# Graph attention with residual and norm: one transfer for the first half of xT, gated opening loads, 11 warm-up matmuls, new engine orders

### Which function is being tuned?

```python
# per graph: x (128 x 384), adj (128 x 128), 12 heads of 32
q, k = x @ Wq.T, x @ Wk.T                    # split into heads
v = x @ Wv.T + bv
a = einsum(q, k) * 384 ** -0.5 + adj         # one adj for all heads
a = where(all(a == 0, axis=-1), -inf, a)     # dead rows
a = nan_to_num(softmax(a, axis=-1))
o = einsum(a, v) @ Wo.T + bo
out = layernorm(x + o)
```

### What does the change do?

The first half of xT is loaded by one transfer and converted by one instruction each for its high and its low part. The first weights are issued ahead of it. Weights part 2 is issued when part 0 has landed, the second half of xT when part 1 has, and part 4 when the first half of xT has. There are 11 warm-up matmuls for 8. The tables of the PSUM banks and the orders on all five engines are new; among other things the scores of graph 0 follow the first projection of group 1, where they had followed the sixth. Operations and their sizes are otherwise the same.

```diff
-WARM_UP = 8
+WARM_UP = 11
...
-QK_BANK = ((3, 2, 3, 1, 3, 2), (3, 2, 3, 2, 1, 3), (3, 1, 2, 1, 2, 3), (3, 2, 0, 2, 3, 2),
-    (2, 0, 2, 3, 2, 0))
+QK_BANK = ((3, 2, 3, 2, 3, 2), (3, 3, 2, 1, 0, 2), (0, 2, 0, 2, 1, 2), (2, 3, 2, 3, 2, 3),
+    (2, 1, 2, 1, 2, 1))
...
         @block.sync
             def load_weights(part):
...
+                if part == 2:
+                    sp.wait_ge(w_loaded[0], 16)
+                if part == 4:
+                    sp.wait_ge(xT_loaded[0], 16)
...
-            def load_first_xT(c):
-                sp.dma_start(xT_raw[:, 0, c, :], xT[0, 0, :, c, :]).then_inc(first_loaded[c], 16)
-
             def load_xT(q, h):
                 if q > 0:
                     sp.wait_ge(*lo_ready(q - 1, h))
+                elif h == 1:
+                    sp.wait_ge(w_loaded[1], 16)
                 sp.dma_start(xT_raw[:, h, :, :], xT[q, h, :, :, :]).then_inc(xT_loaded[h], 16)
...
-            load_first_xT(0); load_weights(0); load_first_xT(1); load_first_xT(2)
+            load_weights(0); load_xT(0, 0)
             for k in range(1, 6):
                 load_weights(k)
             load_xT(0, 1); load_adj(0); load_biases(); load_weights(6); load_xT(1, 0); load_xT(1, 1)
...
         @block.tensor
-                if group > 0:
-                    pe.wait_ge(*hi_ready(q, last_half))
-                for c in range(CHUNKS):
-                    if group == 0:
-                        pe.wait_ge(first_hi_done, c + 1)
+                pe.wait_ge(xT_hi_done, HALVES * q + last_half + 1)
+                for c in range(CHUNKS):
...
             for k in range(0, 6):
                 project_qk(0, k)
-            for k in range(0, 6):
-                project_qk(1, k)
-            scores(0); project_v(0); project_qk(2, 0); scores(1); project_qk(2, 1); project_qk(2, 2)
-            scores(2)
+            project_qk(1, 0); scores(0)
+            for k in range(1, 5):
+                project_qk(1, k)
+            scores(1); project_qk(1, 5)
+            for k in range(0, 4):
+                project_qk(2, k)
+            scores(2); project_qk(2, 4); project_qk(2, 5); scores(3); project_v(0); project_v(1)
...
         @block.scalar
-            keep_first_hi(0); keep_w_hi(0); keep_first_hi(1); keep_first_hi(2); keep_w_hi(1)
-            keep_w_hi(2); keep_qk(0, 0); keep_w_hi(3); keep_w_hi(4); keep_qk(0, 1); keep_w_hi(5)
-            keep_qk(0, 2); keep_xT_hi(0, 1)
+            keep_w_hi(0); keep_xT_hi(0, 0)
+            for k in range(1, 4):
+                keep_w_hi(k)
+            keep_qk(0, 0); keep_w_hi(4); keep_qk(0, 1); keep_w_hi(5); keep_qk(0, 2); keep_xT_hi(0, 1)
...
         @block.vector
-            first_lo_chunk(0); keep_w_lo(0); first_lo_chunk(1); first_lo_chunk(2)
+            keep_w_lo(0); first_lo(0)
             for k in range(1, 6):
                 keep_w_lo(k)
-            first_lo(1); keep_w_lo(6); keep_bias_lo()
-            for r in range(0, 4):
-                bias_row(0, r)
-            sum_row(0, 0); sum_row(0, 1)
+            first_lo(1); bias_row(0, 0); bias_row(0, 1); keep_w_lo(6); bias_row(0, 2); bias_row(0, 3)
+            sum_row(0, 0)
...
```

More of the change, by code:

```diff
@@ L48 @@
 T_COLS = BLOCKS * 2 * HEADS * BLOCK
-QK_BANK = ((3, 2, 3, 1, 3, 2), (3, 2, 3, 2, 1, 3), (3, 1, 2, 1, 2, 3), (3, 2, 0, 2, 3, 2),
-    (2, 0, 2, 3, 2, 0))
[L52 to L55, removed]
+QK_BANK = ((3, 2, 3, 2, 3, 2), (3, 3, 2, 1, 0, 2), (0, 2, 0, 2, 1, 2), (2, 3, 2, 3, 2, 3),
+    (2, 1, 2, 1, 2, 1))
+V_BANK = (1, 2, 2, 1, 3, 3, 2, 3, 2, 1, 0, 1, 2, 3, 2, 2)
+O_BANK = (0, 2, 3, 1, 3, 2, 1, 0, 0, 1, 0, 1, 1, 3, 2, 3)
+Y_BANK = (2, 2, 3, 1, 0, 2, 1, 2, 0, 2, 1, 2, 2, 3, 1, 3)
+PT_BANK = ((1, 3, 0, 1), (1, 0, 3, 2))
 def attention_kernel(nc, x, xT, adj, wqk, wv, wo, biases, out):
@@ L258, in _ @@
                 load_x(k)
[L259 to L264, removed]
+            load_xT(2, 0); load_xT(2, 1); move_graph(0); load_adj(2); move_graph(1); load_x(4)
+            load_xT(3, 0); load_xT(3, 1); move(1); load_adj(3); move(2); load_x(5); store(0); load_x(6)
+            store(1); store(2); move(3); load_x(7); load_x(8); store(3); move(4); load_x(9); load_x(10)
+            store(4); move(5); load_x(11)
             for k in range(5, 8):
                 store(k)
-            load_x(11); move(6); store(8); load_x(12); load_x(13); store(9); store(10); load_x(14)
-            load_x(15)
-            for k in range(11, 16):
+            load_x(12); move(6)
+            for k in range(13, 16):
+                load_x(k)
+            for k in range(8, 16):
                 store(k)
@@ L295, in project_qk @@
                                      stop=False)
-                if group > 0:
-                    pe.wait_ge(*lo_ready(q, last_half))
+                pe.wait_ge(*lo_ready(q, last_half))
                 for c in range(CHUNKS):
-                    if group == 0:
-                        pe.wait_ge(first_lo_done, c + 1)
                     last = nc.tensor.matmul(bank, w_hi[:, part_cols(n, c)], xT_lo[q % 2][:, halves, c, :],
@@ L312, in project_v @@
                 nc.tensor.matmul(bank[:, 0:HIDDEN], ones[:, :], bias_rows[:, 0:HIDDEN], start=True, stop=False)
-                pe.wait_ge(*hi_ready(q, half))
+                pe.wait_ge(xT_hi_done, HALVES * q + half + 1)
                 for c in range(CHUNKS):
@@ L395, in _ @@
                 project_qk(0, k)
-            for k in range(0, 6):
-                project_qk(1, k)
-            scores(0); project_v(0); project_qk(2, 0); scores(1); project_qk(2, 1); project_qk(2, 2)
-            scores(2)
[L400 to L415, removed]
-                transpose_probs(14, k)
-            transpose_probs(15, 0); transpose_probs(15, 1); attend(12); attend(13)
-            transpose_probs(15, 2); transpose_probs(15, 3); project_out(12); project_out(13); attend(14)
@@ L419, in _ @@
-            attend(15); project_out(14); project_out(15)
+            project_qk(1, 0); scores(0)
[5 more added lines that the diff above has]
+            scores(2); project_qk(2, 4); project_qk(2, 5); scores(3); project_v(0); project_v(1)
+            scores(4); project_v(2); project_v(3); scores(5); attend(0); project_v(4); project_out(0)
+            scores(6); project_qk(3, 0); project_qk(3, 1); scores(7)
@@ new lines, in _ @@
+            for k in range(2, 6):
+                project_qk(3, k)
+            attend(1); scores(8); project_v(5); project_out(1); scores(9); attend(2); project_v(6)
+            project_out(2); attend(3); scores(10); project_v(7); project_out(3); attend(4); attend(5)
+            scores(11); project_out(4)
+            for k in range(0, 6):
+                project_qk(4, k)
+            project_out(5); scores(12); attend(6); attend(7); project_v(8); project_out(6)
+            project_out(7); scores(13)
@@ new lines, in _ @@
+            for k in range(9, 12):
+                project_v(k)
+            scores(14); attend(8); attend(9); project_v(12); project_out(8); project_out(9); scores(15)
+            attend(10); attend(11); project_v(13); project_v(14); project_out(10); project_out(11)
+            for k in range(0, 4):
+                transpose_probs(14, k)
+            project_v(15)
+            for k in range(0, 4):
+                transpose_probs(15, k)
+            attend(12); attend(13); project_out(12); project_out(13); attend(14); attend(15)
@@ L421, in _ @@
+            project_out(14); project_out(15)
         @block.scalar
         def _(act):
-            def keep_first_hi(c):
-                act.wait_ge(first_loaded[c], 16)
-                nc.scalar.activation(xT_hi[0][:, 0, c, :], xT_raw[:, 0, c, :], ACT.Copy).then_inc(first_hi_done, 1)
             def keep_xT_hi(q, h):
-                act.wait_ge(xT_loaded[h], 16 * (q + h))
+                act.wait_ge(xT_loaded[h], 16 * (q + 1))
                 if q >= 2:
@@ L497, in _ @@
                 keep_qk(0, k)
[L498 to L501, removed]
-            for r in range(0, 4):
-                exp_row(2, r)
-            for k in range(3, 6):
-                keep_qk(2, k)
@@ L506, in _ @@
-            keep_v(1); keep_v(2); exp_row(3, 0); exp_row(3, 1); keep_xT_hi(2, 0); keep_xT_hi(2, 1)
-            keep_v(3); exp_row(3, 2); exp_row(3, 3); keep_v(4); keep_oT_hi(0)
-            for r in range(0, 4):
-                exp_row(4, r)
[L510 to L514, removed]
+            keep_qk(1, 0); keep_w_hi(6); exp_row(0, 0); keep_bias_hi(); keep_xT_hi(1, 0)
@@ new lines, in _ @@
+            keep_xT_hi(1, 1)
+            for k in range(1, 5):
+                keep_qk(1, k)
+            exp_row(0, 1); exp_row(0, 2); keep_qk(1, 5); exp_row(0, 3); keep_qk(2, 0); exp_row(1, 0)
+            keep_qk(2, 1); keep_w_hi(7)
+            for r in range(1, 4):
+                exp_row(1, r)
+            keep_qk(2, 2); keep_qk(2, 3); exp_row(2, 0); exp_row(2, 1); keep_qk(2, 4); exp_row(2, 2)
+            exp_row(2, 3); keep_qk(2, 5); keep_v(0); keep_v(1)
+            for r in range(0, 4):
```

(155 more changed lines are left out.)

41 lines of the change are left out of this document (3 added, 38 removed).

### Where does the old version spend its time?

One profiled execution on the slowest core, in us unless ns is written; L12 is line 12 of the kernel. 1 busy time (PEld: TensorE's weight loads), 2 busy tenths in 40 slices (PEclk: granted clock), 3 DMA queues, 4 the chain that ended last, 5 costly groups with the idle time before them and its releaser, 6 DMA issues.

```text
span 158.8 us, 4688 instructions; the slowest of 8 cores (156.1 to 158.8 us)
## 1 busy us (share of the span) xinstructions
PE 147.8 (93%) x1390; PEld 127.9 (81%) x1390; DVE 123.1 (78%) x573; ACT 127.7 (80%) x490; POOL 109.0 (69%) x129
## 2 busy tenths in 40 slices
PE   7499999999999999999999999999999999969950
PEld 6199998778898787888998778899898978959840
DVE  1263057869699999978989989989999979864870
ACT  5265497999869999999999969988989938975421
POOL 4000039996999999699499999699298948970421
PEclk9999999999999999999999999999999999999998
DMA  4786996301223235466977866366486587579122
GB/s 103 188 265 219 211 259 184 99 4 47 77 74 85 74 79 123 115 152 188 282 197 178 253 146 150 129 161 160 111 224 144 138 238 195 132 163 293 52 91 99
DMA packets 13948, 24.16 MB, mean 152 GB/s; under 512 B 2914, under 2 KB 9186, under 8 KB 13924
## 3 DMA queue, kind: packets, MB, share of 16 engines
q1 hardware_dynamic: 13924, 23.87, 56.5%
HBM read 9.71 MB, written 3.15 MB: 81 GB/s over the span
## 4 chain that ended last, share of the span: by engine, by line
PE 57%; SPq 28%; DMA 6%; DVE 3%; issue 3%; ACT 1%; POOL 0%; POOLq 0%; DVEq 0%
SPq L236 19%; PE turn_bank L290 11%; PE turn_bank L294 10%; PE turn_bank L301 10%; PE score_bank L332 6%; SPq L245 6%; PE turn_bank L366 4%; DMA xT_raw<-xT_dram 3%; PE turn_bank L382 3%; PE turn_bank L386 3%; PE turn_bank L383 3%; DMA pT<-staging 3%; PE turn_bank L316 2%; PE turn_bank L317 2%; PE turn_bank L320 2%
## 5 line engine op out<-in xcount | busy, mean ns | idle before, releaser
L465 ACT ACTIVATE probs<-neg_a,fold 128x128 f32<-128x128 f32 x192 | 74.4, 396 | 2.7 <-DVE fold L580 2.3
L764 POOL TENSOR_TENSOR probs<-probs,row_scale 128x768 f32<-128x768 f32 x31 | 45.3, 1473 | 3.1 <-DVE row_scale L615 1.8
L580 DVE CUSTOM_DVE_ANT_0 neg_a<-score_bank,adj_sb 128x128 f32<-128x128 f32 x192 | 42.8, 282 | 4.3 <-PE score_bank L332 3.7
L465 ACT ACTIVATION_READ_ACCUMULATOR probs<-neg_a,fold 128x1 f32 x192 | 37.5, 195 | 0.0
L743 POOL TENSOR_TENSOR fold<-neg_a 128x384 f32<-128x384 f32 x32 | 32.3, 1021 | 2.8 <-DVE fold L580 2.8
L634 DVE STREAM_TRANSPOSE staging<-probs 128x768 f32<-128x768 f32 x28 | 27.0, 969 | 1.4 <-POOL probs L764 1.1
L290 PE MATMUL turn_bank<-xT_hi,w_hi 128*128 128x512 f32 (+1 forms) x90 | 24.5, 379 | 2.3 <-ACT xT_hi L425 2.3
L732 POOL TENSOR_TENSOR xT_lo<-xT_raw,xT_hi 128x768 fp32r<-128x768 f32 x6 | 11.3, 1908 | 19.9 <-ACT xT_hi L432 19.9
L301 PE MATMUL turn_bank<-xT_lo,w_hi 128*128 128x512 f32 (+1 forms) x90 | 22.8, 364 | 0.0
L294 PE MATMUL turn_bank<-xT_hi,w_lo 128*128 128x512 f32 (+1 forms) x90 | 22.8, 364 | 0.0
L290 PEld LDWEIGHTS turn_bank<-xT_hi,w_hi 128*128 128x128 f32 x90 | 16.1, 206 | 5.8 <-ACT xT_hi L425 3.0
(11 more groups left out here) (55 smaller groups left out, 248.3 us busy)
## 6 DMA issues: line engine op xcount, KB each, us to landing
pT<-staging SPq DMA_DIRECT2D x96, 96.0 KB, 2.3
x_sb<-x_dram SPq DMA_DIRECT2D x16, 192.0 KB, 4.0
out_dram<-y_sb SPq DMA_DIRECT2D x16, 192.0 KB, 2.2
xT_raw<-xT_dram SPq DMA_DIRECT2D x7, 384.0 KB, 4.2
pT<-staging SPq DMA_DIRECT2D x32, 48.0 KB, 2.0
staging<-wqk_dram SPq DMA_DIRECT2D x6, 192.0 KB, 6.0
adj_sb<-adj_dram SPq DMA_DIRECT2D x4, 256.0 KB, 7.0
staging<-wv_dram SPq DMA_DIRECT2D x1, 576.0 KB, 3.8
```

Of the source, the lines that this page charges most:

```text
L465: last = nc.scalar.activation(probs[t % PROB_BUFS][:, u, :], neg_a[t % NEG_BUFS][:, u, :], ACT.Exp, bias=fold[t % NEG_BUFS][:, u, N // 2:N ...
L580: last = nc.vector.tensor_tensor_reduce(out=neg_a[t % NEG_BUFS][:, u, :], in0=score_bank[:, r, c * N:(c + 1) * N], in1=adj_sb[q % 2][:, b, ...
L764: nc.gpsimd.tensor_tensor(probs[t % PROB_BUFS][:, u, :], probs[t % PROB_BUFS][:, u, :], row_scale[t % 2][:, u].unsqueeze(2).broadcast_to([ ...
```

### How fast was the old version?

| | before |
|---|---|
| measured time, median of 3 (lowest, highest) | 160.47 us (160.22 to 160.71) |
| profiled execution: time / span of the slowest core | 160.69 us / 158.8 us |
| PE busy (TensorE matmuls) | 147.8 us, 93% |
| PEld busy (weight loads) | 127.9 us, 81% |
| ACT busy (ScalarE) | 127.7 us, 80% |
| DVE busy (VectorE) | 123.1 us, 78% |
| POOL busy (GpSimd) | 109.0 us, 69% |
| chain that ended last, by engine | PE 57%, SyncE's queue 28%, DMA 6%, DVE 3% |

### What happened to the run time?

The kernel now needs 1.4% less time.

| | before | after |
|---|---|---|
| measured median | 160.59 us (4 runs, 160.22 to 161.37) | 158.81 us (4 runs, 158.14 to 158.92) |
| profiled execution: time / span of the slowest core | 160.69 / 158.8 us | 158.14 / 156.0 us |

The ratio is 0.986, with a 95% interval of 0.982 to 0.990: faster by 1.4%, or about 2.3 us. The same pair was timed once more later: 158.92 us (6 runs) beside 160.63 us (11 runs), ratio 0.990 (0.986 to 0.994), about 1.6 us. So the change gives 1.6 to 2.3 us. The forecast was 157.0 us, a gain of 3.5 us.

What follows compares the result with a forecast made beforehand. The prediction took TensorE to bound the kernel almost everywhere, with VectorE nearly full too. From 160.5 us it took 1.2 us for the earlier projection and 2.3 us for faster matmuls: 157.0 us, range 155.2 to 159.8 us.

Steps and rivals of the forecast that it cites:

- The clock gives 2.3 us: Opening projections: unbroken TensorE activity brings faster matmuls sooner; ten groups from 0.64 to 0.35 us give 2.9 us, 2.3 taken.
- no gap ahead of the projections: Opening on TensorE: eleven warm-up matmuls end at 6.2 us, xT is converted about 6.3 us, so no idle time.
- The projection starts 1.2 us sooner, and that lies on the path: Opening: first projection starts 1.5 us sooner, less 0.3 us for two early matmuls; counts fully, as TensorE hardly waits afterwards.
- A head start absorbs small flaws of the new orders: After the opening: earlier first scores give VectorE and ScalarE a head start that should absorb small flaws; no size given.
- The slower case: Mid-kernel: one badly placed bank or residual makes TensorE wait 5 us in all, about 162 us; chance of slower 0.14.

### Why was the prediction right on the direction and too large in size?

**The main cause** of the faster kernel is the three more warm-up matmuls. With WARM_UP raised from 8 to 11 in the old kernel, and nothing else, the time fell to 0.990 of before (0.986 to 0.994), about 1.6 us of the 1.6 to 2.3 us that the whole change gives. With WARM_UP put back to 8 in the new kernel, and nothing else, the time was 0.999 of before (0.995 to 1.003). What the three matmuls do is bring TensorE's clock up from its lower level (1.2 GHz) to its upper one (2.4 GHz) before the real work, or as it starts. With eight, the clock first rose on six of the eight cores only at 9.9 to 14.0 us, well into the real matmuls; with eleven it rose on all eight cores by 6.7 us. On two cores it had risen by 4.3 us and fell again after idle time, with eight and with eleven alike. Groups of three matmuls at the slow rate (0.64 us for 0.35 us) went from 5.75 per core to 1.1 when the three were added to the old kernel: 4.6 x 0.29 = 1.3 us by traces taken in two sessions. Whether it is the longer activity or the shorter idle time behind it that brings the clock up was not tried apart, as adding matmuls changes both.

**"The clock gives 2.3 us": right mechanism, mis-sized.** The prediction counted ten groups of three matmuls at 0.64 us on the one core that the page shows, set their worth at 2.9 us and took 2.3 us. That unbroken activity brings the fast matmuls sooner was right. But that core was the worst of the eight: nine groups lay wholly at the slow rate there, while the eight cores had 4, 4, 3, 7, 9, 6, 8 and 5. Mending the worst core alone could give 1.0 us at most, as its span was 158.8 us and the next core's 157.8 us. And TensorE was expected to have no gap ahead of the projections: it had one of 0.69 us on the profiled core and 2.12 us on another, and two cores of the new kernel still drop to the slow rate. Measured with the three matmuls alone: 1.6 us.

**"The projection starts 1.2 us sooner, and that lies on the path": the step that failed.** The start came nearly as forecast, at 6.49 us for 7.83 us on the profiled core, and xT was converted at 6.34 us where 6.3 us had been estimated. But new waits came behind it. TensorE, full from 8 to 24 us before, is idle for 1.78 us of them after. ScalarE, whose order puts the second half of xT ahead of emptying two banks, waits 1.33 us for that transfer until 12.54 us, and TensorE waits for the bank. The scores of graph 1 wait 0.64 us for VectorE at 22 us, as VectorE computes the low part of the V weights, 1.82 us long, in the middle of its work on graph 0. That TensorE hardly waited in the old trace had been carried over to new orders with a faster TensorE; it held for mid-kernel only. That each of these waits costs time at the end is read from the trace and was not tried by moving an instruction. What was run is the loads: with the old three transfers, no gates, the new orders and 11 warm-up matmuls the kernel takes 158.13 us, beside 158.92 us for the new kernel, with overlapping intervals (0.983 to 0.992 and 0.986 to 0.994). So the one transfer and the gates give nothing that these runs resolve. In the old orders, the new loads added to 11 warm-up matmuls gave 0.992 for 0.990, again no gain, although the single profiles of the two show the first scores 0.9 us and the last matmul 0.8 us earlier (means of the eight cores). A gain of a few tenths of a per cent from the loads stays possible within the intervals.

**"A head start absorbs small flaws of the new orders".** The first scores do come earlier, at 16.05 us for 23.23 us on the profiled core. The orders by themselves are worth nothing measurable: with the old opening the kernel with the new orders took 1.002 of before (0.998 to 1.006). With 11 warm-up matmuls the new orders gave 0.986 to 0.990 against 0.990 and 0.992 for the old ones; whether they add a few tenths of a per cent there stays open.

**The slower case** that was named, 5 us of new waits in mid-kernel, did not come: from 45 to 95 us TensorE is busy 49.70 us, against 49.66 us before.

The Trainium skill, "TensorE: Matmul & The Clock Gate", section "Part 1: The HAM clock gate", says that the array's clock is gated to half or passed in full by how busy the engine has been of late, and that the point of change varies from run to run. The traces here agree: two rates, 0.64 and 0.35 us for the same three matmuls, with zero to nine slow groups for the same program on different cores, here the new orders with the old loads and eight warm-up matmuls.

### What carries over to other kernels?

Look at whether the clock has risen by the end of the warm-up matmuls, on every core and by the spacing of the matmuls; a clock shown as 1.00 can stand for a stretch without a record. Where it has not, add warm-up matmuls into the idle time ahead of the first real one before touching the loads: here three more, one constant, gave most of what the change of loads, orders and warm-up gave together. Count the slow matmuls on every core and not only on the slowest, since a gain read from the worst core is too large when the others lie close behind. When the opening gets faster, read the next waits anew, as the same order can leave the engine that bounds the kernel waiting for a transfer that used to be early enough.

### What did the runs show of the hardware that was not expected?

The clock can stay at its lower level long into the real work. In the old kernel TensorE ran eight warm-up matmuls back to back from 0.98 to 4.76 us, had gaps of about 1.1 and 1.2 us up to 7.83 us on core 4, and was busy without a gap from there; the full clock came at 14.0 us.

The clock can also fall after the idle time is over: in the new kernel with 8 warm-up matmuls TensorE was idle for 1.57 us until 6.30 us on the slowest core, worked fast until about 8.0 us, and then ran at a granted clock of 0.50 until about 11.4 us, busy all of 8 to 11 us. Core 4 shows the same after an idle time of 2.03 us. So the cost of an idle gap is not always seen at its end.

On one of the chips all cores had stretches of 5 to 15 us at a granted clock of 0.81, in all four kernels profiled there. The window of 20 to 24 us in the old orders with the new opening, core 4, on that chip:

```profile
20.00:24.00 4.00, 4.00 (x38) 3.72 (x39) 2.99 (x25) 3.51 (x15) 4.00 (x3) 0.81 1.02 288
```

and of the kernel before, core 4, in the first runs:

```profile
20.00:24.00 4.00, 4.00 (x53) 3.86 (x51) 2.31 (x2) 3.84 (x8) 1.62 (x1) 1.00 1.00 252
```

The kernel before took 161.94 us on that chip and 160.6 us in the runs before and after. Ratios are therefore taken to the kernel before on the same chip only. The Trainium skill, "TensorE: Matmul & The Clock Gate", section "Seeing it yourself", names a limiter that lowers the clock to 13/16 when three cores of a die run dense matmuls. The 0.81 is that figure; but here all eight cores work in all runs, with TensorE busy for 93% of the span or more, and the profiles taken in the other two sessions have no stretch at 0.81. So that many cores at work did not suffice to bring it about.
